# A vision-transformer kernel: expert blocks gathered by token lists instead of scattered into padded rows

## The chip, the cores and the metric

The kernel runs on one core of one Trainium2 chip. The metric is the device time of one execution in microseconds (us); lower is better. A core has five engines that run their own instruction streams and meet only at semaphores: PE (TensorE, matrix products), DVE (VectorE), ACT (ScalarE), POOL (GpSimd, which also prepares the DMAs that it issues) and SP (SyncE, here a queue of DMAs).

## The reference

A wavelet stage turns images of 8 x 256 x 256 into tokens, an attention layer follows, and then a layer of eight experts. Only the last one is touched. There are 2048 tokens of 256 numbers; each token goes to exactly one expert, the one with the largest router logit:

```python
logits = jnp.einsum('bsd,de->bse', x, router_w) + router_b
top1 = jnp.argmax(jax.nn.softmax(logits, axis=-1), axis=-1)
out = jnp.zeros_like(x)
for i in range(8):
    h = jnp.einsum('bsd,df->bsf', x, w1[i]) + b1[i]      # 256 -> 2048
    a, g = jnp.split(h, 2, axis=-1)
    y = jnp.einsum('bsh,hd->bsd', a * jax.nn.sigmoid(g), w2[i]) + b2[i]
    out = out + jnp.where((top1 == i)[..., None], y, 0.0)
h = h + out          # x above is the layer norm of h
```

## The kernel before

Three stages follow one another: `tokens_stage`, `attention_stage` and `feed_forward_stage` (from line 976). In the last one 128 tokens make a tile (16 tiles) and four tiles a group (NG = 4 groups). A row of `xh` holds, for one token, the normalised values, the values of h and, in a last word, the token's number.

**Routing.** For each group, PE projects the attention output, DVE adds it to h and takes the statistics (`normalise`), ACT normalises, PE turns the tile and multiplies by the router's weights. DVE's `choose(g)` makes `hot` (0/1, which expert) and the running count per expert; PE's `rank(g)` counts with 0/1 matrices how many tokens of the same expert stand before each; DVE's `place(g)` reads off the token's slot. The order on DVE is written out: in round g come the additions and norms of group g, `choose(g-1)`, `place(g-2)`; the last `place(3)` follows the total count (L1343 on PE).

**Sorting the tokens.** Every expert owns a region of 2176 rows in the DRAM tensor `xs_scratch`. POOL scatters each tile to its slots with an indirect DMA (L1213, 16 of them). SP writes 128 rows of padding behind the last token of each expert (L1161, 8 DMAs, at a row number read from `pad_i`) and one spare block (L1166). DVE then works out, in a row of small dependent steps (L1617 to L1648), which expert and which start row each of the 23 blocks of 128 rows has: `block_i`, `row_i`. Each step waits for the one before.

**The blocks.** POOL waits for all of this (L1230 to L1232) and loads blocks 0 and 1 with a plain DMA of 128 successive rows (L1220, `load_block`). Then the engines run through 23 blocks k. The products are made from three pairs of high and low parts. ACT makes the high parts (`w1_parts` L1465, `w2_parts` L1471), DVE the low part of w1 (`w1_rest`, L1661), POOL that of w2 (L1243, halves 0 and 1). Between its two halves POOL sends the result of block k-1 (L1225, an indirect DMA to the token's rows) and loads block k+2 (L1220). PE makes `hidden(k, 0)`, the second half of block k-1, `hidden(k, 1)` and so on (L1364). DVE's `rows_out` (L1681, `yo`) adds h. Two experts' weights fit in SBUF; SP loads the next expert when the last block of an older one has its low parts (L1169, L1170: waits for DVE's `w1_low` and POOL's `w2_low`), and ACT waits for it through a small `relay` DMA.

The order that matters in POOL's loop is this:

```python
if half == 0:
    if k:
        send_block(k - 1)
    if k + 2 < BLOCKS:
        if k >= 2:
            pool.wait_ge(y_sent[k % 2], 16 * (k // 2))
        load_block(k + 2)
```

## Time and profile before

| what | value |
|---|---|
| median of 3 runs | 916.54 us (914.18 to 918.75) |
| time of the profiled execution | 919.82 us |
| its span, first to last instruction | 918.2 us |
| mean granted TensorE clock | 0.867 of 2.4 GHz |
| PE busy | 667.9 us (73%) |
| DVE busy | 574.0 us (63%) |
| ACT busy | 389.8 us (42%) |
| POOL busy | 315.6 us (34%) |

The span is 1.6 us shorter than the time of the same execution. The busy shares are means over very different stretches: the feed-forward stage begins at about 498 us, its routing runs until 570 us, its block loop from 599 us to the end. A row of a timeline gives start, duration, engine, line, operation and shapes; in brackets stands how long the engine had been idle before and what released it. "x4" merges four instructions, and their common duration is from the first start to the last end.

### The profile page before, as it was taken

To read this page: it belongs to the slowest core of one execution; us is meant where nothing else is said; L and a number is where in the kernel's file an instruction comes from. 1 tells how busy PE (TensorE), PEld (TensorE's weight loads), DVE (VectorE), ACT (ScalarE), POOL (GpSimd) and SP (SyncE) were. 2 spreads that over 40 slices of the span, in tenths; PEclk is the share of its full clock that TensorE was granted. 3 is DMA by queue.
4 is the path that set the end of the run, shared out by engine and by line. 5 is a ranking of instruction groups with operands and counts; after the bars stand their busy time and mean duration, and the time that the engine had idled before them with its cause. 6 is when DMAs were issued, how large, how long until landed. Compare 5 with 4: busy or idle time off the path is not lost. (4 is left out here: it accounts for less than half of the span.)

```text
span 918.2 us, 15537 instructions
## 1 busy us (share of the span) xinstructions
PE 667.9 (73%) x5864; PEld 504.7 (55%) x5864; DVE 574.0 (63%) x922; ACT 389.8 (42%) x607; POOL 315.6 (34%) x328
## 2 busy tenths in 40 slices
PE   0026915987866899688885576089799799999994
PEld 0013414975654689566664465056566566666663
DVE  6886505777766037699911455358668578787781
ACT  0052300644433345255531244056646466666661
POOL 5202403013213410512124504334544445555554
PEclk9999766579888885799999676589989899999999
DMA  9104494115354410422213903800444234231000
GB/s 230 43 0 157 134 135 124 34 30 93 72 80 64 87 31 1 136 73 70 54 42 107 361 5 127 171 25 18 172 164 148 60 141 170 98 106 30 26 21 1
DMA packets 42049, 83.61 MB, mean 91 GB/s; under 512 B 8629, under 2 KB 28687, under 8 KB 39288
## 3 DMA queue, kind: packets, MB, share of 16 engines
q1 hardware_dynamic: 34968, 62.92, 25.3%
q0 software_dynamic: 7008, 19.69, 8.4%
q8 instruction: 48, 0.79, 0.4%
q14 instruction: 25, 0.20, 0.1%
HBM read 64.28 MB, written 19.23 MB: 91 GB/s over the span
## 5 line engine op out<-in xcount | busy, mean ns | idle before, releaser
L1364 PE MATMUL psum<-w1p,xt 128*128 128x512 f32 x552 | 155.7, 419 | 24.1 <-DVE xt L1668 24.1
L1661 DVE TENSOR_TENSOR w1p<-w1s,w1p 128x2048 fp32r<-128x2048 f32 x46 | 129.2, 2810 | 46.3 <-ACT w1p L1465 46.3
L1364 PEld LDWEIGHTS psum<-w1p,xt 128*128 128x128 f32 x552 | 100.8, 196 | 57.0 <-DVE xt L1668 28.2
L919 DVE TENSOR_REDUCE negm<-ps_attn 128x2 bf16<-128x512 f32 x128 | 83.3, 686 | 43.4 <-PE ps_attn L691 42.8
L1243 POOL TENSOR_TENSOR w2p<-w2s,w2p 128x1024 fp32r<-128x1024 f32 x46 | 109.4, 2378 | 0.0
L1465 ACT ACTIVATE w1p<-w1s 128x2048 fp32r (+1 forms) x46 | 88.2, 1920 | 13.6 <-DMA relay<-in_router_b 10.1
L636 POOL COPY q<-mrow 8x1024 bf16<-8x1024 bf16 x32 | 33.2, 1037 | 175.3 <-ACT mrow L842 175.2
L927 DVE TENSOR_TENSOR st<-ps_attn,st 128x512 f32<-128x512 f32 x128 | 81.7, 684 | 6.6 <-PE ps_attn L713 6.5
L689 PE MATMUL ps_attn<-k,q 96*128 96x256 bf16 x256 | 70.8, 305 | 18.0 <-DMA k<-k_scratch 17.0
L1364 PE MATMUL psum<-w2p,ut 128*128 128x256 f32 x552 | 77.0, 289 | 4.3 <-POOL w2p L1243 3.5
L848 ACT ACTIVATE st<-st 128x1024 f32<-128x1024 f32 x64 | 67.8, 1060 | 27.4 <-DVE st L927 27.4
L909 DVE COPY st<-ps_attn 128x512 f32<-128x512 f32 x64 | 44.3, 692 | 45.5 <-PE ps_attn L675 45.5
L1462 ACT ACTIVATE eg<-psum 128x512 f32<-128x512 f32 x46 | 27.5, 598 | 105.5 <-PE psum L1377 105.5
L1364 PEld LDWEIGHTS psum<-w2p,ut 128*128 128x128 f32 x552 | 68.8, 191 | 5.4 <-issue 5.3
L691 PE MATMUL ps_attn<-ident_h,st 128*128 128x128 bf16 x512 | 70.7, 239 | 0.0
L691 PEld LDWEIGHTS ps_attn<-ident_h,st 128*128 128x128 bf16 x512 | 61.5, 120 | 3.9
L675 PE MATMUL ps_attn<-q,e_full 96*128 96x128 bf16 x512 | 57.2, 289 | 5.6 <-DVE k L589 5.6
L675 PEld LDWEIGHTS ps_attn<-q,e_full 96*128 96x128 bf16 x512 | 56.8, 123 | 6.0 <-issue 6.0
L833 ACT ACTIVATE st<-ps_attn 128x512 f32<-128x512 f32 x64 | 38.1, 597 | 36.6 <-PE ps_attn L675 36.6
L713 PE MATMUL ps_attn<-q,k 104*128 104x128 bf16 x512 | 47.0, 225 | 7.7 <-POOL q L636 3.8
L1225 POOL DMA_INDIRECT out<-yo,xb x23 | 25.6, 1115 | 77.3 <-DVE yo L1681 77.2
L268 POOL TENSOR_TENSOR parts<-rest,parts 128x512 bf16<-128x512 f32 x16 | 18.5, 1155 | 95.2 <-DVE parts L378 95.2
(213 smaller groups left out, 1141.1 us busy)
## 6 DMA issues: line engine op xcount, KB each, us to landing
w1s<-in_w SPq DMA_DIRECT2D x8, 2048.0 KB, 7.8
k<-k_scratch SPq DMA_DIRECT2D x192, 64.0 KB, 2.3
w2s<-in_w SPq DMA_DIRECT2D x8, 1024.0 KB, 10.7
xb<-xs_scratch POOLq DMA_DIRECT2D x23, 256.5 KB, 3.0
rpv<-in_ext_v POOLq DMA_DIRECT2D x32, 128.0 KB, 2.7
q_scratch<-parts SPq DMA_DIRECT2D x8, 384.0 KB, 4.9
k_scratch<-parts SPq DMA_DIRECT2D x8, 384.0 KB, 5.2
q<-q_scratch SPq DMA_DIRECT2D x6, 512.0 KB, 17.7
```

The lines of the kernel that those rows point to most:

```text
L675: ins = pe.matmul(ps[:, bank, j * NB:(j + 1) * NB], e_full[:, at:at + P], q2[0:STACK, :, :, q, :], start=True, stop=True)
L689: pe.matmul(out, q2[0:STACK, u, b // 2, :, b % 2], k2[0:STACK, u % KSLOTS, b, :], start=True, stop=False)
L691: ins = pe.matmul(out[:, c * P:(c + 1) * P], s_high[:, c, u, b // 2, :, b % 2, 1], ident_h[:, :], start=False, stop=(c == KC - 1))
L713: ins = pe.matmul(ps[:, 4 + f % 2, j * WQ:(j + 1) * WQ], k2[0:STACK + B, u % KSLOTS, b, c * P:(c + 1) * P], q2[:, u, b // 2, :, b % 2], st ...
L848: act.activation(part, part, ACT.Exp, scale=SCALE).then_inc(raised, 1)
L909: dve.tensor_copy(st[:, 1, :, :, QG * g:QG * (g + 1), :].rearrange("p h b q i -> p (h b) q i"), ps[:, 2 * (g % 2) + 1, :].rearrange("p (q ...
L919: dve.tensor_reduce(negm[:, n % 2, 2 * pair:2 * pair + 2], ps[:, pair, :].rearrange("p (b k) -> p b k", b=2), AX.X, ALU.max, negate=True). ...
L927: dve.tensor_tensor(part, ps[:, 4 + f % 2, :].rearrange("p (b i q) -> p b q i", b=2, i=2), part, ALU.add).then_inc(added, 1)
L1243: pool.tensor_tensor(w2p[1][:, half, :, :], w2s[:, bass.ds(e % WSLOTS, 1), half * HC:(half + 1) * HC, :].rearrange("p o c n -> p (o c) n") ...
L1364: pe.matmul(out, x[a][c], w[b][c], start=(start and i == 0 and c == 0), stop=False)
L1465: act.activation(w1p[0][:, half, :, :, :], w1s[:, bass.ds(e % WSLOTS, 1), :, :].rearrange("p o c (a h n) -> p (o c) a h n", a=2, h=HALVES) ...
L1661: dve.tensor_tensor(w1p[1][:, half, :, :, :], w1s[:, bass.ds(e % WSLOTS, 1), :, :].rearrange("p o c (a h n) -> p (o c) a h n", a=2, h=HALV ...
```

## The change

The rows of `xh` lose their last word (512 numbers instead of 513) and are written in token order by SP to `rows_scratch`, one DMA a group, as soon as the group is normalised. The scatter, the padding, the spare block, `pad_i`, `row_i` and `spare_i` are gone. Instead each block gets a list of 128 token numbers, `block_ids`. It is a product: `where` holds, for each token, a 0/1 row that says at which of the 128 places of its block it stands, times the token's number in two parts; `found` says in which of the 23 blocks it stands. 32 products on PE (two parts, 16 tiles) sum up the number at every place of every block. A place without a token becomes a number out of range, which the indirect DMAs skip. `where` lies in the memory of `eg` and `u`. `load_block` is now an indirect DMA that gathers by the list, `send_block` scatters by the same list. POOL clears the four block buffers once.

```diff
-ROW = 2 * D + 1
+ROW = 2 * D
@@ sync (SP)
-            sp.wait_ge(pads_ready, 1)
-            for e in range(EXPERTS):
-                at = sp.value_load(pad_i[0:1, e:e + 1], min_val=0, max_val=EXPERTS * CAP - P)
-                sp.dma_start(xs_dram[bass.ds(at, P), :], pad[:, :]).then_inc(pad_sent, 16)
-
+            for g in range(NG):
+                sp.wait_ge(normed, LN_GROUP * (g + 1))
+                sp.dma_start(rows_of(rows_dram, g), xh[:, LN_GROUP * g:LN_GROUP * (g + 1), :]).then_inc(rows_sent, 16)
             sp.wait_ge(blocks_ready, 1)
...
@@ gpsimd (POOL)
-            pool.memset(ones_f[:, :], 1.0).then_inc(made, 1)
-            pool.memset(pad[:, :], 0.0).then_inc(made, 1)
-            pool.iota(xh[:, :, 2 * D].bitcast(I32), pattern=[[P, NWIN], [S, B]], base=0, channel_multiplier=1
-                      ).then_inc(made, 1)
-            pool.iota(pad[:, 2 * D:2 * D + 1].bitcast(I32), pattern=[[1, 1]], base=NOWHERE, channel_multiplier=0
-                      ).then_inc(made, 1)
...
+            for i in range(XSLOTS):
+                pool.memset(xb[i][:, :], 0.0).then_inc(xb_clear, 1)
...
-                at = pool.value_load(row_i[0:1, k:k + 1], min_val=0, max_val=EXPERTS * CAP)
-                pool.dma_start(xb[k % XSLOTS][:, :], xs_dram[bass.ds(at, P), :]).then_inc(xb_in[k % XSLOTS], 16)
+                pool.indirect_dma_start(xb[k % XSLOTS][:, :], None, rows_dram,
+                                        bass.IndirectOffsetOnAxis(block_ids[:, k:k + 1].bitcast(U32), 0),
+                                        bounds_check=TOK - 1, oob_is_err=False).then_inc(xb_in[k % XSLOTS], 16)
...
-            pool.wait_ge(scattered, 16 * TT)
-            pool.wait_ge(pad_sent, 16 * EXPERTS)
+            pool.wait_ge(rows_sent, 16 * NG)
+            pool.wait_ge(ids_ready, 1)
@@ tensor (PE)
-                pe.matmul(at.rearrange("p (t e) -> p t e", e=EXPERTS), ones_f[:, :],
-                          expert_row[0:1, :].unsqueeze(1).broadcast_to([1, LN_GROUP, EXPERTS]), start=False, stop=True
+            pe.wait_ge(slots_ready, NG)
+            pe.wait_ge(filled, 1)
+            for part in range(2):
+                for i in range(TT):
+                    ins = pe.matmul(psum[:, 5, 32:32 + BLOCKS], where[part][:, i, :], found[:, i, :],
+                                    start=(part == 0 and i == 0), stop=(part == 1 and i == TT - 1))
+            ins.then_inc(sought, 1)
@@ vector (DVE), place(g)
-                dve.tensor_copy(slot[:, t], slot_f[:, t]).then_inc(slots_ready, 1)
+                follow(dve.tensor_tensor(far[:, :, :], slot_f[:, t].unsqueeze(2).broadcast_to([P, LN_GROUP, TT - 1]),
+                                         thresh[:, 1:TT].unsqueeze(1).broadcast_to([P, LN_GROUP, TT - 1]), ALU.is_ge))
+                follow(dve.tensor_reduce(place_f[:, 0, t], far[:, :, :], AX.X, ALU.add))
+                follow(dve.scalar_tensor_tensor(place_f[:, 1, t], place_f[:, 0, t], -float(P), slot_f[:, t],
+                                                ALU.mult, ALU.add))
...
+                for i in range(t.start, t.stop):
+                    counted_step(dve.tensor_scalar(where[0][:, i, :], within, place_f[:, 1, i:i + 1], row_no_f,
+                                                   ALU.is_equal, ALU.mult))
+                    ins = dve.tensor_scalar(where[1][:, i, :], within, place_f[:, 1, i:i + 1],
+                                            float(P * (2 * (i % B) + i // B + 1)), ALU.is_equal, ALU.mult)
...
+            dve.wait_ge(sought, 1)
+            ids = psum[:, 5, 32:32 + BLOCKS]
+            follow(dve.tensor_scalar(ids_f[:, :], ids, 0.5, float(NOWHERE), ALU.is_lt, ALU.mult))
+            dve.scalar_tensor_tensor(block_ids[:, :], ids, -float(P), ids_f[:, :], ALU.add, ALU.add
+                                     ).then_inc(ids_ready, 1)
```

Order of the instructions, from the two programs. On POOL, in block k = 2 of the loop before (`row_i` holds the start rows of the blocks):

```order
L1237 TENSOR_LOAD block_i
L1237 ISA x2
L1241 TENSOR_TENSOR idle_p<-idle_p 1x1 [waits w2_high]
L1243 ISA
L1243 TENSOR_TENSOR w2p<-w2s,w2p 128x1024
L1225 DMA out<-yo,xb 2048x256 [waits y_out]
L1219 TENSOR_LOAD row_i [waits y_sent0]
L1219 ISA x2
L1220 ISA
L1220 DMA xb<-xs_scratch 128x513
```

and in the same block after the change:

```order
L1237 TENSOR_LOAD block_i
L1237 ISA x2
L1241 TENSOR_TENSOR idle_p<-idle_p 1x1 [waits w2_high]
L1243 ISA
L1243 TENSOR_TENSOR w2p<-w2s,w2p 128x1024
L1224 DMA out<-yo,block_ids 2048x256 [waits y_out]
L1217 DMA xb<-rows_scratch,block_ids 128x512 [waits y_sent0]
```

The load stays at its place, behind the send and ahead of the second half of w2's low part; it takes its addresses from `block_ids` and no longer from a register. On DVE, the end of the routing before, from the total count on:

```order
L1617 TENSOR_TENSOR past<-psum,floats 128x8 [waits counted]
L1618 CAST pad_i<-past 128x8 [waits step]
L1593 TENSOR_TENSOR placed<-psum,hot 128x32 [waits ranked]
L1595 TENSOR_REDUCE slot_f<-placed 128x4 [waits step]
L1596 CAST slot<-slot_f 128x4 [waits step]
L1620 TENSOR_TENSOR over<-psum,floats 128x8x15
L1622 TENSOR_REDUCE past<-over 128x8 [waits step]
```

and after the change, from the last of the wide steps of `place(3)` to the lists and the first low part of w1 (`at_first`, `turn`, `found` say in which block a token stands):

```order
L1616 TENSOR_SCALAR u<-floats,place_f 128x128
L1649 TENSOR_TENSOR at_first<-hot,first 128x128
L1651 TENSOR_REDUCE turn<-at_first 128x16 [waits step]
L1652 TENSOR_TENSOR turn<-turn,place_f 128x16 [waits step]
L1653 TENSOR_TENSOR found<-turn,floats 128x368 [waits step]
L1656 CAST start_i<-first 128x8
L1657 TENSOR_TENSOR later<-first,floats 128x161
L1659 TENSOR_REDUCE block_f<-later 128x23 [waits step]
L1660 CAST block_i<-block_f 128x23 [waits step]
L1664 TENSOR_SCALAR ids_f<-psum 128x23 [waits sought]
L1665 SCALAR_TENSOR_TENSOR block_ids<-psum,ids_f 128x23 [waits step]
L1679 TENSOR_TENSOR w1p<-w1s,w1p 128x2048 [waits w1_high,blocks_ready]
```

The first of these rows is the last of eight wide steps that each `place` now has (L1614 and L1616, in turn); they stand ahead of what follows. The wait for PE's 32 products (`sought`) stands ahead of `w1_rest` of block 0.

## Rows read from the trace of the kernel before

**Rows 1.** The page: its first line.

```profile
span 918.2 us, 15537 instructions
```

**Rows 2.** The chain of waits, 570 to 600 us (start, duration, what).

```profile
569.50 0.18 DVE slot L1596
...
580.67 11.91 DMA xs_scratch<-pad
...
594.23 3.39 DMA xb<-xs_scratch
...
598.92 0.44 DVE xt L1668
```

**Rows 3.** The timeline of POOL, 569 to 600 us.

```profile
576.41 0.97 POOL L1213 DMA_INDIRECT xs_scratch<-xh,slot  x1 [0.30 <-issue]
577.68 2.19 POOL L1213 DMA_INDIRECT xs_scratch<-xh,slot  x1 [0.30 <-issue]
...
594.23 0.58 POOL L1220 DMA_DIRECT2D xb<-xs_scratch  x1 [12.08 <-issue]
```

**Rows 4.** The timeline of SP, the whole stage.

```profile
529.45 1.73 SPq L1144 DMA_DIRECT2D relay<-in_router_b  x2
```

**Rows 5.** The chain of waits, 500 to 509 us.

```profile
501.61 0.14 POOL ones_f L1181
...
502.79 0.47 POOL pad L1184
...
503.76 0.12 POOL xh L1191
...
504.01 0.13 POOL pad L1195
```

**Rows 6.** The timeline of DVE, 557 to 577 us.

```profile
557.04 1.41 DVE L1549 BATCH_NORM_STATS2 stats<-xh 128x6 f32<-128x256 f32 x4
...
567.19 0.19 DVE L1575 TENSOR_TENSOR logits<-psum,rb 128x32 f32<-128x32 f32 x1 [4.30 <-PE psum L1300]
...
570.02 0.17 DVE L1617 TENSOR_TENSOR past<-psum,floats 128x8 f32<-128x8 f32 x1 [0.35 <-PE psum L1343]
...
571.36 0.28 DVE L1620 TENSOR_TENSOR over<-psum,floats 128x120 f32<-128x120 f32 x1
...
574.00 0.33 DVE L1635 TENSOR_TENSOR later<-past,floats 128x161 f32<-128x161 f32 x1
...
576.73 4.49 DVE L1661 TENSOR_TENSOR w1p<-w1s,w1p 128x2048 fp32r<-128x2048 f32 x2
```

**Rows 7.** The timeline of PE and its weight loads, at 159 and 570 us.

```profile
159.09 5.17 PE L675 MATMUL ps_attn<-q,e_full 96*128 96x128 bf16 x45 [5.62 <-DVE k L589]
...
569.94 0.16 PEld L1315 LDWEIGHTS psum<-hot,ones 128*128 128x128 bf16 x3
```

**Rows 8.** The timeline of the block loop, 754 to 890 us, four engines.

```profile
754.85 0.41 DVE L1681 TENSOR_TENSOR yo<-psum,xb 128x256 f32<-128x256 f32 x1
756.11 1.23 POOL L1225 DMA_INDIRECT out<-yo,xb  x1 [3.33 <-DVE yo L1681]
757.33 0.58 POOL L1220 DMA_DIRECT2D xb<-xs_scratch  x1
758.06 2.39 POOL L1243 TENSOR_TENSOR w2p<-w2s,w2p 128x1024 fp32r<-128x1024 f32 x1
758.87 3.72 DVE L1661 TENSOR_TENSOR w1p<-w1s,w1p 128x2048 fp32r<-128x2048 f32 x1 [1.12 <-ACT w1p L1465]
764.04 1.66 PE L1364 MATMUL psum<-w1p,xt 128*128 128x512 f32 x6 [0.63 <-DVE xt L1668]
765.26 2.33 DVE L1661 TENSOR_TENSOR w1p<-w1s,w1p 128x2048 fp32r<-128x2048 f32 x1 [0.67 <-ACT w1p L1465]
...
889.98 1.66 PE L1364 MATMUL psum<-w1p,xt 128*128 128x512 f32 x6 [0.62 <-DVE xt L1668]
```

**Rows 9.** The instructions of L1225: count, min/median/max ns, first and last start.

```profile
L1225 POOL DMA_INDIRECT out<-yo,xb x23: 993/1125/1278, 629.0 to 910.6; - x23
```

More of the change, by code:

```diff
@@ L986, in feed_forward_stage @@
         xh = sb("xh", [P, TT, ROW])
-        pad = sb("pad", [P, ROW])
+        block_ids = sb("block_ids", [P, BLOCKS], I32)
+        found = sb("found", [P, TT, BLOCKS], BF16)
+        far = sb("far", [P, LN_GROUP, TT - 1])
+        ints2 = sb("ints2", [P, P + 1 + 2 * EXPERTS * EXPERTS], I32)
+        floats2 = sb("floats2", [P, P + 1 + 2 * EXPERTS * EXPERTS])
+        earlier = sb("earlier", [P, EXPERTS, EXPERTS])
+        before = sb("before", [P, EXPERTS, EXPERTS])
+        first = sb("first", [P, EXPERTS])
+        at_first = sb("at_first", [P, TT, EXPERTS])
+        turn = sb("turn", [P, TT])
+        place_f = sb("place_f", [P, 2, TT])
+        ids_f = sb("ids_f", [P, BLOCKS])
         xb = [sb(f"xb{i}", [P, ROW]) for i in range(XSLOTS)]
@@ L1102, in feed_forward_stage @@
         y_sent = [sem(f"y_sent{i}") for i in range(2)]
-        iota8, expert_row = floats[:, 0:EXPERTS], floats[:, EXPERTS:2 * EXPERTS]
+        iota8 = floats[:, 0:EXPERTS]
+        where = [a[:, :, :].rearrange("p a n -> p (a n)").bitcast(BF16).rearrange("p (i r) -> p i r", r=P) for a in (eg, u)]
+        within, row_no_f = floats2[:, 0:P], floats2[:, P:P + 1]
         thresh = floats[:, 2 * EXPERTS:2 * EXPERTS + EXPERTS * TT]
@@ L1531, in split_biases @@
                 dve.wait_ge(bias_in, 32)
[L1532 removed]
+                dve.wait_ge(made, 11)
                 follow(dve.tensor_copy(pick[:, :, :], pick_f))
@@ L1616, in _ @@
             counts = psum[:, 5, 0:EXPERTS]
-            follow(dve.tensor_tensor(past[:, 1, :], counts, expert_row, ALU.add))
-            dve.tensor_copy(pad_i[:, :], past[:, 1, :]).then_inc(pads_ready, 1)
-            place(NG - 1)
             follow(dve.tensor_tensor(over[:, :, 0:TT - 1], counts.unsqueeze(2).broadcast_to([P, EXPERTS, TT - 1]),
                                      thresh.rearrange("p (e t) -> p e t", e=EXPERTS)[:, :, 1:], ALU.is_gt))
-            follow(dve.tensor_reduce(past[:, 1, :], over[:, :, 0:TT - 1], AX.X, ALU.add))
@@ L1623, in _ @@
-            follow(dve.tensor_scalar(past[:, 0, :], past[:, 1, :], 1.0, None, ALU.add))
-            at, shift = 0, 1
-            while shift < EXPERTS:
-                follow(dve.tensor_copy(past[:, at + 1, 0:shift], past[:, at, 0:shift]))
-                follow(dve.tensor_tensor(past[:, at + 1, shift:], past[:, at, shift:], past[:, at, 0:EXPERTS - shift],
-                                         ALU.add))
-                at, shift = at + 1, 2 * shift
-            first = past[:, 4, :]
-            follow(dve.tensor_tensor(first, past[:, at, :], past[:, 0, :], ALU.subtract))
@@ L1632, in _ @@
-            follow(dve.tensor_copy(start_i[:, :], first))
-            follow(dve.tensor_scalar(past[:, 5, :], past[:, 0, :], -float(P), float(CAP), ALU.mult, ALU.add))
+            follow(dve.tensor_reduce(past[:, 0, :], over[:, :, 0:TT - 1], AX.X, ALU.add))
+            follow(dve.scalar_tensor_tensor(before[:, :, :], past[:, 0, :].unsqueeze(1).broadcast_to([P, EXPERTS, EXPERTS]),
+                                            1.0, earlier[:, :, :], ALU.add, ALU.mult))
+            follow(dve.tensor_reduce(first[:, :], before[:, :, :], AX.X, ALU.add))
@@ new lines, in _ @@
+            place(NG - 1)
+            hot_all = hot[:, :, :, :].rearrange("p g t e -> p (g t) e")
+            follow(dve.tensor_tensor(at_first[:, :, :], hot_all, first[:, :].unsqueeze(1).broadcast_to([P, TT, EXPERTS]),
+                                     ALU.mult))
+            follow(dve.tensor_reduce(turn[:, :], at_first[:, :, :], AX.X, ALU.add))
+            follow(dve.tensor_tensor(turn[:, :], turn[:, :], place_f[:, 0, :], ALU.add))
+            dve.tensor_tensor(found[:, :, :], turn[:, :].unsqueeze(2).broadcast_to([P, TT, BLOCKS]),
+                              block_no.unsqueeze(1).broadcast_to([P, TT, BLOCKS]), ALU.is_equal).then_inc(filled, 1)
@@ L1635, in _ @@
+            counted_step(dve.tensor_copy(start_i[:, :], first[:, :]))
             follow(dve.tensor_tensor(later[:, :, :], first[:, 1:].unsqueeze(1).broadcast_to([P, BLOCKS, EXPERTS - 1]),
```

82 lines of the change are left out of this document (36 added, 46 removed).

## The prediction, on record before the changed kernel ran

> **What bounds the kernel now.** I read the page first, for the span [rows 1] and for the time of the same execution, 919.82 us. Then I read the chain of waits around the one long hole in front of the block loop, the timelines of the engines there, and last the timeline of one block in the middle of the loop.
>
> The hole is plain in the chain [rows 2]. The last slots of group 2 are ready at 569.68. The first block's tokens are ready for TensorE (DVE's `xt`) at 598.92 + 0.44 = 599.36. The 30 us between are mostly DMA: the last padding DMA takes 11.91 us from 580.67 to land at 592.58, because the scatter and the padding queue up behind one another, and then the load of block 0 takes 3.39 us from its start. DVE's own small steps end at 576.7, where `w1_rest` starts [rows 6], so the arithmetic is not what is waited for.
>
> In the loop the wait is another one, and it decides how much of a gain is kept. Look at one block [rows 8]: the low part of w1 on DVE starts at 758.87 and takes 3.72 us, though the same operation takes 2.33 us at 765.26. It overlaps POOL's low part of w2, which started before it, at 758.06, and ends at 760.45. DVE ends at 762.59, that is 2.14 us after POOL. So the one that starts first runs, and the other does nearly all its work afterwards. After DVE's w1 come the gate and `xt`, and PE starts the next block at 764.04 after 0.63 us of idling for `xt`. POOL's w2 in turn started late because it stands behind the send (start 756.11) and the load (757.33, 0.58 us), which began with `yo` at 754.85. POOL is only a third busy, but this stretch of it is on the path of the loop.
>
> **The change, part by part.** I follow the path from the set-up to the first `xt`, in the times of this execution.
>
> *Set-up.* The chain runs through POOL's constants at 500 to 508 us [rows 5]. Four that leave it cost 0.14 + 0.47 + 0.12 + 0.13 = 0.86 us; the new constants stand behind the ones that DVE waits for. I take -0.84 us; the bounds are -0.86 and 0 (where a DMA of the biases would be late instead).
>
> *Groups 0 to 2.* Every `place` loses one 0.17 us step and gets three small steps and eight wide ones of 128 elements. Small dependent steps follow at their duration plus 0.03 us (0.28 at 571.36, the next one at 571.67). I put `far`, 60 elements, and its sum at 0.25 us each (between 0.17 for 8 elements and 0.28 for 120) and the third at 0.20: 0.70 us. Of wide independent steps the nearest row is the four statistics in 1.41 us [rows 6]: 0.35 us each for 256 elements, or 0.21 for 128 at about 1.05 ns an element (the slope from 0.28 for 120 to 0.33 for 161 is 1.2). Eight cost 1.68 us; bounds 0.14 (two elements at a time) and 0.30 each (no overlap). For group 1 the 4.30 us of idle time in front of 567.19 hides all 2.4 us; group 0 has a conversion of 257 elements more and is hidden by gaps of about 2 us between the additions, of which each waits for PE; if not, about 1 us more.
>
> *From group 2 to the lists.* The step that was at 569.50 starts at 568.66. Then: 0.70, the eight 1.68, 0.35 for the way to PE and back (569.67 to 570.02), the sums over the counts 0.31 + 0.32 + 0.25 + 0.25 = 1.13, `place(3)` 0.22 + 0.22 + 0.70 = 1.14 and its eight 1.68. That is 575.34. Then `at_first`, `turn` twice, and `found` with 368 elements (0.33 + 207 x 1.04 ns = 0.55): 1.38, so 576.72.
>
> *32 products on PE.* Moving 23 columns, each with its own 128 x 128 bf16 weights. Three such loads take 0.16 us together, and the slowest steady stream of bf16 products is 45 in 5.17 us, 0.115 each, with 128 columns [rows 7]. I take 0.05, near the first row, since few columns move: 1.6 us, plus 0.3 for the start, the end and the semaphore. Bounds: 0.03 and 0.115 each, 1.0 to 3.7. Then two steps of 0.20: `block_ids` is ready at 579.1.
>
> The row has three loads in 0.16 us. The Trainium skill (TensorE: Matmul & The Clock Gate, LDWEIGHTS) says that a load takes its number of columns over 1.2 ns, 107 ns here; by that the products would take 3.4 us, an estimate from the page, and the loop would start 1.8 us later than in my sum.
>
> *SP.* It is through with its relays at 531.2 [rows 4], so each group's rows (1 MB) are written as soon as they are normalised, the last at about 563; at the 100 to 200 GB/s of the routing they have landed by 573, ahead of the lists. I price this at 0. The 9 padding DMAs and 16 scatters go.
>
> *First gather.* POOL starts 0.3 us after the lists, 579.4. An indirect DMA takes POOL 0.97 us, but 2.19 us where DVE's `w1_rest` runs beside it [rows 3], and it runs here too: both are released by the lists. Landing is 3.39 - 0.58 = 2.8 us after POOL is done. Tokens are there at 579.4 + 2.19 + 2.8 = 584.4; without the stretch 1.2 us sooner. `w1_rest` (4.49 us for two) ends at 583.6 and is covered. From tokens to `xt` it takes 599.36 - 597.62 = 1.74: 586.1. **The loop starts 13.3 us sooner.** With all the bounds together: 1.4 + 2.1 + 0.84 less makes 9.0, and 1.1 + 0.6 + 1.2 more makes 16.2.
>
> While DVE's w1 ran, POOL's DMA took 2.19 us. The Trainium skill (SBUF — State Buffer, Who interferes with whom) says that the later of the two waits until the earlier is done; if DVE were first, POOL would need 2.25 + 0.97 = 3.2 us and the loop would begin 1.0 us later.
>
> *The loop.* Each load is now an indirect DMA. The like of it in the loop is L1225: 0.99 to 1.28, median 1.13 us [rows 9]. Two in a row on POOL have a gap of 0.30 [rows 3]; a plain load behind L1225 has none. So w2 starts later by 1.1 + 0.3 - 0.58 = 0.8 us; bounds 0.97 - 0.58 = 0.4 and 1.28 + 0.3 - 0.58 = 1.0. Behind it on POOL are the low part of w2 and the next send; DVE's w1 waits for the first, and SP's load of the next expert too. What does it cost? `yo`, which starts the leg on POOL, comes out of the ACT-DVE sequence of the block before, and the leg decides the start of the next PE block. So the circle through POOL closes over two blocks, and holds one load: each second block start moves by 0.8 us, the blocks between by the circle of their own. PE's waits for `xt` of 0.6 us stand from 764.04 to 889.98, 10 steps of 12.59 us, so there is no slack to eat. Counted through all 23 blocks, with the steps that wait for weights (they too hang on POOL's w2), 10 such delays add up at the last block: 10 x 0.8 = **8.0 us back**, bounds 4 and 10. POOL's w2 would then start 0.4 us later in its block and still ahead of DVE's w1 (0.81 us behind it now), so the order stays.
>
> **Sum.** -13.3 + 8.0 = -5.3 us. The profiled execution would take 914.5 us. It lay 3.3 us above the median of the runs shown, 916.54, so I forecast 911.2. The two bounds are -16.2 + 4 = -12.2 and -9.0 + 10 = +1.0, 904 to 918.
>
> **Rivals.**
> A. *The gather costs nothing in the loop.* POOL is idle for 3.33 us ahead of each send, and could look free. Against it speaks that DVE ends 2.14 us after POOL in the block shown. Time: 916.5 - 13.3 = 903.2. Chance 0.14.
> B. *The gather is stretched in the loop as well.* Place: POOL between send and w2, beside DVE's operations. If each gather takes the 2.19 us of the row at 577.68, a load costs 2.19 + 0.30 - 0.58 = 1.91 more, ten of them 19.1, and the kernel is slower: 916.5 - 13.3 + 19.1 = 922.3. It breaks even at 1.33 us more per load and is slower by 0.5% from 1.79. Against it: none of 23 sends at the same place took over 1.28 [rows 9], and the gather should end before w1 starts. Chance 0.10.
> C. *The lists come late.* Wide steps at 0.30, products at 0.115 and no gain in the set-up leave a start 9.0 us sooner, and the loop takes 8 back: 915.5, no change. For it speaks that nothing like a wide step with a per-token operand stands in this trace. Chance 0.16.
> The forecast has 0.60.
>
> **Range and chances.** A measurement of this kernel tells changes above about 0.5%, 4.6 us, from none. The forecast's own range is 907 to 916; a bit over half of it (0.36) is faster by more than 0.5%, the rest (0.24) within. A adds 0.14 to faster, C 0.14 to same and 0.02 to slower, B 0.10 to slower. So faster 0.50, same 0.38, slower 0.12. The range that holds 8 in 10 goes from just under A to just under B: 902 to 920.
>
> **What would show it.** (1) No long DMA in the chain ahead of the loop; first `xt` done at about 586, between 583 and 590. (2) The eight wide steps at 0.21 us spacing, the 32 products in 1.6 us. (3) The first gather stretched to about 2.2 us on POOL. (4) In the loop, POOL's step from the start of the load to the start of w2 at 1.5 instead of 0.73 us, DVE's w1 still ending 2.1 us after POOL's w2, the PE step at 13.0 instead of 12.59, PE's wait for `xt` at 1.0 instead of 0.6. I am wrong if the PE step stays at 12.6 (A), if gathers in the loop take over 2 us (B), or if the lists are ready after 583 (C).

## The result

The changed kernel takes 940.38 us (median of 4 runs, 936.13 to 942.18) and the kernel before 917.64 us (4 runs, 914.18 to 923.65) in the same comparison: a ratio of 1.023, 95% interval 1.017 to 1.030. It is slower by about 23 us. The prediction was 911.2 us, range 902 to 920, with a chance of 0.12 for slower. It was wrong, in sign too. Two executions further below, one with the delay of 500 elements and one with that of 600, fell into a slower state of the chip, and the times and ratios leave them out.

The profiled execution of the changed kernel took 940.89 us, with a span of 939.1 us. Its page, beside that of the kernel before, says that DVE is busier (606.7 us for 574.0) and PE too (686.3 us for 667.9), with the mean granted clock down from 0.867 to 0.849 of full speed. The two groups of the page that changed most (busy us, mean ns, idle before it and its releaser):

```profile
L1370 PE MATMUL psum<-w1p,xt 128*128 128x512 f32 x552 | 172.5, 454 | 35.9 <-DVE xt L1686 35.9
L1672 DVE TENSOR_SCALAR eg<-eg 128x512 f32<-128x512 f32 x46 | 58.7, 1275 | 52.4 <-ACT eg L1468 52.0
```

In the kernel before, the same two groups read:

```profile
L1364 PE MATMUL psum<-w1p,xt 128*128 128x512 f32 x552 | 155.7, 419 | 24.1 <-DVE xt L1668 24.1
L1654 DVE TENSOR_SCALAR eg<-eg 128x512 f32<-128x512 f32 x46 | 27.8, 605 | 30.1 <-ACT eg L1462 30.1
```

The products have become slower, PE waits longer for `xt`, and one small DVE step, the gate (0.5 x tanh + 0.5), takes twice its time on the mean. Three stretches tell where: the one ahead of the loop, the loop, and one period of the loop (two blocks).

```profile
core 0: us, PE busy (x) PEld busy (x) DVE busy (x) ACT busy (x) POOL busy (x), PEclk, DMA share, GB/s
569.00:585.00 16.00, 2.09 (x40) 1.55 (x40) 12.35 (x36) 0.45 (x2) 4.03 (x2) 0.50 0.12 33
585.00:939.00 354.00, 303.03 (x1447) 212.21 (x1447) 248.55 (x228) 185.38 (x205) 166.94 (x136) 0.90 0.21 70
749.42:779.98 30.56, 26.58 (x126) 18.74 (x126) 23.82 (x21) 16.30 (x18) 14.48 (x12) 0.89 0.34 122
```

And of the kernel before the loop and a period of it:

```profile
core 0: us, PE busy (x) PEld busy (x) DVE busy (x) ACT busy (x) POOL busy (x), PEclk, DMA share, GB/s
599.00:918.00 319.00, 282.36 (x1447) 201.28 (x1447) 225.78 (x228) 184.69 (x205) 156.57 (x136) 0.97 0.25 84
751.46:776.62 25.16, 24.09 (x126) 17.20 (x126) 20.14 (x21) 16.21 (x19) 13.47 (x13) 1.00 0.44 155
```

In this pair of traces the loop starts 14.3 us sooner (585.0 for 599.4), a little more than forecast. Then it takes 354.0 us in place of 319.0. Of these 35.0 us PE is busy for 20.7 (303.03 - 282.36, with 1447 records in both) and idle for 14.3. The busy part goes with the clock: 0.90 for 0.97 of full speed in the loop.

Of the 14.3 us not all belong to the change. The experiments below leave the part ahead of the loop as it is, or nearly so, and their traces show how far its end moves by itself. In the nine executions with the old front the loop starts at 591.9 to 599.4 us, in the eight with the new one at 580.8 to 586.2; the medians, 595.0 and 584.3, are 10.6 us apart. The profiled execution of the kernel before has the latest start of its nine, so the cost of the loop is to be set against some 11 us of gain rather than 14.

The stretch of the start, with the lists made by products:

```profile
575.59 0.54 DVE L1653 TENSOR_TENSOR found<-turn,floats 128x368 bf16<-128x368 f32 x1
576.27 0.58 PE L1348 MATMUL psum<-found,eg 128*128 128x23 bf16 x16 [5.42 <-DVE found L1653]
576.70 0.58 PE L1348 MATMUL psum<-found,u 128*128 128x23 bf16 x16
577.54 0.18 DVE L1665 SCALAR_TENSOR_TENSOR block_ids<-psum,ids_f 128x23 int32<-128x23 f32 x1
577.64 4.48 DVE L1679 TENSOR_TENSOR w1p<-w1s,w1p 128x2048 fp32r<-128x2048 f32 x2
578.67 2.27 POOL L1217 DMA_INDIRECT xb<-rows_scratch,block_ids  x1 [60.34 <-DVE block_ids L1665]
583.41 0.66 PE L1361 MATMUL psum<-ident,xb 128*128 128x128 f32 x2 [6.12 <-DMA xb<-rows_scratch,block_ids]
584.58 0.42 DVE L1686 TENSOR_TENSOR xt<-psum,xt 128x256 fp32r<-128x256 f32 x1 [2.46 <-ACT xt L1483]
```

The loss is in the loop, and it repeats every two blocks. This is half of such a period, to be read beside [rows 8]:

```profile
769.22 1.02 POOL L1224 DMA_INDIRECT out<-yo,block_ids  x1 [3.31 <-DVE yo L1699]
770.54 1.01 POOL L1217 DMA_INDIRECT xb<-rows_scratch,block_ids  x1 [0.30 <-issue]
771.22 5.03 DVE L1679 TENSOR_TENSOR w1p<-w1s,w1p 128x2048 fp32r<-128x2048 f32 x1 [1.11 <-ACT w1p L1471]
771.73 2.37 POOL L1243 TENSOR_TENSOR w2p<-w2s,w2p 128x1024 fp32r<-128x1024 f32 x1
775.75 0.54 POOL L1241 TENSOR_TENSOR idle_p<-idle_p 1x1 f32<-1x1 f32 x1 [1.66 <-ACT w2p L1477]
776.17 2.70 DVE L1672 TENSOR_SCALAR eg<-eg 128x512 f32<-128x512 f32 x1
776.25 2.33 POOL L1243 TENSOR_TENSOR w2p<-w2s,w2p 128x1024 fp32r<-128x1024 f32 x1
778.91 0.69 DVE L1676 TENSOR_TENSOR u<-psum,eg 128x512 f32<-128x512 f32 x1
779.51 0.41 DVE L1686 TENSOR_TENSOR xt<-psum,xt 128x256 fp32r<-128x256 f32 x1
```

Send, gather, the second half of w2, and DVE's w1 ending 2.15 us after it (776.25 for 774.10): this is as forecast, but for the start of w2, which stands 0.51 us behind that of w1 and not ahead. By then ACT has also released the first half of w2 of the next block, and POOL starts it at 776.25, just as DVE comes to the gate at 776.17. The gate takes 2.70 us instead of 0.41 and ends when w2 has ended, 778.58, plus 0.29. After it come `u` and `xt`, and PE starts its next block 3.72 us late:

```profile
779.98 2.93 PE L1370 MATMUL psum<-w1p,xt 128*128 128x512 f32 x6 [3.72 <-DVE xt L1686]
783.38 2.74 PE L1370 MATMUL psum<-w1p,xt 128*128 128x512 f32 x6
```

Six such products take 1.66 us elsewhere. The granted clock was 1.00 while PE worked ahead of the wait, and 0.50, the lower of the two levels (1.2 GHz), behind it:

```profile
768.50:776.30 7.80, 7.72 (x45) 5.91 (x45) 6.66 (x5) 4.78 (x7) 5.09 (x6) 1.00 0.07 23
779.98:785.50 5.52, 5.52 (x12) 3.66 (x13) 3.08 (x3) 0.00 (x0) 1.31 (x2) 0.50 0.03 7
```

The sum closes: a pair of blocks takes 30.56 us (749.42 to 779.98) for 25.16 before (751.46 to 776.62), which is 5.40 more. For the same 126 records PE is busy for 26.58 us instead of 24.09, 2.49 more, nearly all in the two groups of products behind the wait at its start (2.93 and 2.67 for 1.66 each). It is idle for 3.98 us instead of 1.07, 2.91 more: one wait of 3.72 stands where each block had one of 0.3 to 0.7. Waits of 3.3 to 3.7 us for `xt` stand nine times in the loop of the changed kernel. Before there were two long ones, of 5.1 and 5.8 us, both in blocks that had waited for weights, and both with the gate held for 2.71 us.

### The profile page after: what moved, and what is told of

Its sections match the earlier page's. It is cut to its first block and busy times, and to the rows that moved or that the text cites. A ratio compares the mean times of both kernels' runs of the same rounds, so it can differ in the third digit from the quotient of the medians.

```text
span 939.1 us, 15461 instructions
## 1 busy us (share of the span) xinstructions
PE 686.3 (73%) x5888; PEld 514.5 (55%) x5888; DVE 606.7 (65%) x954; ACT 390.5 (42%) x607; POOL 314.7 (34%) x316
## 5 line engine op out<-in xcount | busy, mean ns | idle before, releaser
L1370 PE MATMUL psum<-w1p,xt 128*128 128x512 f32 x552 | 172.5, 454 | 35.9 <-DVE xt L1686 35.9
L1370 PEld LDWEIGHTS psum<-w1p,xt 128*128 128x128 f32 x552 | 111.4, 216 | 73.1 <-DVE xt L1686 38.8
L1679 DVE TENSOR_TENSOR w1p<-w1s,w1p 128x2048 fp32r<-128x2048 f32 x46 | 122.0, 2654 | 36.3 <-ACT w1p L1471 35.9
L1672 DVE TENSOR_SCALAR eg<-eg 128x512 f32<-128x512 f32 x46 | 58.7, 1275 | 52.4 <-ACT eg L1468 52.0
L1224 POOL DMA_INDIRECT out<-yo,block_ids x23 | 23.8, 1034 | 91.2 <-DVE yo L1699 87.4
```

Source lines behind the costliest of these rows:

```text
L1370: pe.matmul(out, x[a][c], w[b][c], start=(start and i == 0 and c == 0), stop=False)
L1672: dve.tensor_scalar(eg[:, half, :], eg[:, half, :], 0.5, 0.5, ALU.mult, ALU.add).then_inc(gate_step, 1)
L1679: dve.tensor_tensor(w1p[1][:, half, :, :, :], w1s[:, bass.ds(e % WSLOTS, 1), :, :].rearrange("p o c (a h n) -> p (o c) a h n", a=2, h=HALV ...
```

## The experiments

The theory, H1: the longer load on POOL makes DVE's gate come so late that it meets POOL's next w2; the gate is held, PE waits and is then granted the lower clock. The rivals: H2, the gather itself costs (it holds DVE's w1, or its descriptors are slow); H3, the tokens land late; H4, the loop that starts 14 us sooner falls into a bad phase, whatever the load is. "Loop" below is the time from the first product of w1 to the end of the span, in the profiled execution: 318.8 us before, 354.0 in the changed kernel. Where 95% intervals stand, they are of the ratio to the kernel before.

**1. The changed kernel with a plain load.** This kernel leaves out the gathering: it loads rows of the wrong tokens and serves for its time alone. (The edit is cut; the wait for `blocks_ready` also moves ahead of the first two loads.)

```
-                pool.indirect_dma_start(xb[k % XSLOTS][:, :], None, rows_dram,
-                                        bass.IndirectOffsetOnAxis(block_ids[:, k:k + 1].bitcast(U32), 0),
-                                        bounds_check=TOK - 1, oob_is_err=False).then_inc(xb_in[k % XSLOTS], 16)
+                at = pool.value_load(block_i[0:1, k:k + 1], min_val=0, max_val=EXPERTS - 1) * P
+                pool.dma_start(xb[k % XSLOTS][:, :], rows_dram[bass.ds(at, P), :]).then_inc(xb_in[k % XSLOTS], 16)
```

> The changed kernel, but each block's load is a plain DMA of 128 successive rows instead of an indirect one. The rows that arrive are the wrong tokens, so this kernel leaves out the gathering; lists, block plan and everything else stay. H1 (the longer load pushes POOL's next w2 into DVE's gate step, and PE then waits and slows down): the load is short again, the 3.7 us waits of PE for `xt` in every second block go, the loop takes 319 us as before, plus nothing, and the time is about 903 us. H4 (the loop that starts 14 us sooner falls into the bad pattern by its phase, whatever the load is): waits and granted clock stay as in the changed kernel, 940 us. H3 (tokens land late): same as H1, but PE would have to be seen waiting for the landing of the loads in the changed kernel in most blocks.

Measured: 902.62 us, ratio 0.983 (0.978 to 0.988), loop 317.2 us. The gate group is back at 599 ns on the mean. H4 falls: the same early start (583.2 us) with a short load is 15 us faster than the kernel before. The whole loss in the loop comes with the load.

**2. The kernel before with a delay behind the load.** Nothing of the change is in it, only POOL time of the size that the gather adds. H2, H3 and H4 are all absent from it.

```
                             load_block(k + 2)
+                        pool.memset(xh[:, 0:2, 0:380], 0.0)
```

> The kernel before the change with a memset of 760 elements (about 0.75 us of POOL) behind each plain load, ahead of the second half of w2: the delay that the indirect load brought, and nothing of the change itself. H1: the same pattern appears, PE waits of 3 to 4 us for `xt` in every second block and granted clock 0.90 in the loop, loop 350 us, time about 950 us. H2 and H4 (something of the gather, or the early start): only the delay itself, 8 us or less, time 917 to 925 us.

Measured: 948.26 us, ratio 1.033 (1.027 to 1.038), loop 351.6 us. The memset holds POOL up for 0.70 us. The rows repeat those of the changed kernel to within a few hundredths:

```profile
804.12 2.71 DVE L1655 TENSOR_SCALAR eg<-eg 128x512 f32<-128x512 f32 x1
804.20 2.34 POOL L1243 TENSOR_TENSOR w2p<-w2s,w2p 128x1024 fp32r<-128x1024 f32 x1
806.86 0.69 DVE L1659 TENSOR_TENSOR u<-psum,eg 128x512 f32<-128x512 f32 x1
807.47 0.41 DVE L1669 TENSOR_TENSOR xt<-psum,xt 128x256 fp32r<-128x256 f32 x1
807.94 1.66 PE L1365 MATMUL psum<-w1p,xt 128*128 128x512 f32 x4 [3.58 <-DVE xt L1669]
```

So a delay of this size is enough for the loss; that the load is an indirect DMA is not needed. H2 and H3 fall as its cause.

**3. The changed kernel, POOL waits for the gate.** The gathers and their place stay; only the meeting of gate and w2 is taken away.

```
                     pool.wait_ge(w2_high, HALVES * k + half + 1)
+                    if half == 0:
+                        pool.wait_ge(gate_step, HALVES * k + 2)
```

> The changed kernel with one more wait: POOL starts the first half of w2 of a block only when DVE has done the gate step of the same block's second half. The gathers stay. H1: the gate takes 0.4 us again in place of 2.7, the 3.7 us waits of PE go, the granted clock of the loop is back at 0.96 or so, loop 320 to 328 us, time 905 to 913 us. H2 (the indirect load itself holds DVE's w1 back or lands late): DVE's w1 still takes 5 us and PE still waits about 3 us, time above 930 us.

Measured: 917.04 us, ratio 0.998 (0.995 to 1.002), loop 330.9 us. It is the effect that H1 forecast, though the time is 4 us above its range: 23 us of the loss go, the loop's granted clock is 0.95, and the gate group's mean is 499 ns. What stays is a steady step of 13.4 us, each block alike, against 12.6 before: the load's 0.8 us, now in every block, since with this wait POOL's and DVE's work close a circle over one block:

```profile
760.75 4.53 DVE L1680 TENSOR_TENSOR w1p<-w1s,w1p 128x2048 fp32r<-128x2048 f32 x1 [1.11 <-ACT w1p L1472]
765.21 0.41 DVE L1673 TENSOR_SCALAR eg<-eg 128x512 f32<-128x512 f32 x1
765.77 0.18 POOL L1242 TENSOR_TENSOR idle_p<-idle_p 1x1 f32<-1x1 f32 x1 [2.64 <-DVE eg L1673]
```

DVE's w1 is still 4.5 us long, so the cheap waits of 0.9 to 1.5 us for `xt` in this steady stretch come with the load (and the new wait), and the dear ones of 3.7 us from the gate. Two long waits of PE are left in this kernel, 3.32 us at 681.8 and 2.99 us at 711.1. No gate is held ahead of them (0.42 us each); there ACT had waited for weights. The granted clock of the 4 us behind them was 0.65 and 0.50 all the same, so the slower products go with the wait and not with the gate.

**4. The changed kernel without the gate step.** u = (tanh + 1) x psum in one operation that reads PSUM, and the factor 0.5 on the copies of the turned units.

```
-                dve.tensor_scalar(eg[:, half, :], eg[:, half, :], 0.5, 0.5, ALU.mult, ALU.add).then_inc(gate_step, 1)
-                dve.wait_ge(gate_step, n)
-                dve.tensor_tensor(u[:, half, :], psum[:, 2 * half, :], eg[:, half, :], ALU.mult).then_inc(gated, 1)
+                dve.scalar_tensor_tensor(u[:, half, :], eg[:, half, :], 1.0, psum[:, 2 * half, :], ALU.add, ALU.mult
+                                         ).then_inc(gated, 1)
... (the factor 0.5 in units_out on ACT and units_rest on DVE)
```

> The changed kernel without DVE's gate step: u = (tanh + 1) x psum in the one operation that reads PSUM anyhow, and the factor 0.5 is put on the copies of the turned units. The load stays where it is. H1 (it is the gate step, from SBUF to SBUF, that POOL's w2 holds up): nothing is left to be held, the 3.7 us waits go, time 900 to 915 us. If any DVE operation at that place is held by POOL's w2, `u` takes 2.9 us in the gate's place and the time stays at 935 to 940 us.

Measured: 903.37 us, ratio 0.986 (0.981 to 0.991), loop 319.9 us: 37 us faster than the changed kernel. `u` stays short at the very place where the gate was held:

```profile
752.95 5.04 DVE L1679 TENSOR_TENSOR w1p<-w1s,w1p 128x2048 fp32r<-128x2048 f32 x1 [1.57 <-ACT w1p L1471]
757.48 0.56 POOL L1241 TENSOR_TENSOR idle_p<-idle_p 1x1 f32<-1x1 f32 x1 [1.64 <-ACT w2p L1477]
757.91 0.67 DVE L1675 SCALAR_TENSOR_TENSOR u<-eg,psum 128x512 f32<-128x512 f32 x1
758.00 2.38 POOL L1243 TENSOR_TENSOR w2p<-w2s,w2p 128x1024 fp32r<-128x1024 f32 x1
```

w1 is as late as it was and w2 starts within 0.1 us of `u`, and yet `u` takes 0.67 us. So what is held is the gate's operation from SBUF to SBUF, and not every operation of DVE at this place.

**5 and 6. The fold in the kernel before, and with the delay.** They ask whether the fold is worth 37 us by itself, and what the delay costs where no gate can be held.

> The kernel before the change without DVE's gate step, as in the experiment on the changed kernel. It says what the fold is worth where the pattern is rare: two waits of 5 to 6 us after waits for weights, and one DVE step of 0.4 us on the path of each second block. 905 to 915 us. The fold in the changed kernel was worth 37 us; if that were a gain of the fold as such and not of the pattern, the same 37 us would come here, 881 us.

> The kernel before the change with the 760-element memset behind each load and without the gate step. The memset alone cost 31 us. H1: without a gate step to be held the delay costs 0 to 12 us against the folded kernel without the memset, 910 to 922 us. If the delay costs by itself, about 31 us more than the folded kernel: 935 to 945 us.

Measured: the folded kernel before takes 908.40 us (ratio 0.989, 0.986 to 0.993), loop 310.1 us; with the delay it takes 915.35 us (0.997, 0.994 to 0.9995), loop 321.0 us. The fold alone is worth 10 us (its two longest waits for `xt` are 2.7 and 2.5 us, for 5.8 and 5.1), and the delay of 0.70 us costs 7 us with the fold and 31 without. Both came out as H1 said. Set beside experiment 4 they also say what the change is worth in a kernel without a gate step: 903.4 for 908.4 us, from two comparisons on different chips. In the traces the loop starts 14.1 us sooner (580.8 for 594.9, the new front's earliest start beside a middling one of the old) and takes 9.8 us more (319.9 for 310.1).

**7 to 11. How much delay it takes.** The kernel before with smaller memsets.

> The kernel before the change with a memset of 200 elements (0.2 us) behind each load. The delay of 0.77 us cost 31 us. A threshold (H1: nothing happens until POOL's w2 is late by the 0.38 us that it starts behind DVE's gate step): only the delay itself in each block or each second one, 2 to 5 us, time 919 to 923 us, and the gate step still 0.4 us in nearly all blocks. If the cost goes with the delay (a line through 0 and 31 us): 8 us, 926 us, with PE waits of 1.3 us or so everywhere.

> The kernel before the change with a memset of 400 elements (about 0.4 us) behind each load. Memsets of 200 elements cost nothing that could be told (0.27%, interval 0 to 0.5%), 760 elements 31 us. H1 (the margin of 0.38 us): just beyond it, so the gate step is held in many blocks and the time is 935 to 945 us. If the cost goes with the delay beyond about 0.2 us: 31 x 0.2 / 0.57 = 11 us, 929 us.

> The kernel before the change with a memset of 500 elements (0.5 us) behind each load. With 400 elements the gate step was held in 1 pair of blocks more than without, and the steps of the undisturbed blocks were 12.85 us for 12.57; with 760 nearly every pair of blocks took 30.5 us instead of 25.1. H1 with a threshold of its own between 0.4 and 0.77: each pair of blocks is either near 26 us or near 30.5, and the time goes up in such jumps. Here most pairs still near 26: 926 to 934 us. Rival (cost in proportion): every pair takes a bit more, 27 to 28 us, time 934 us.

> The same with 600 elements (0.6 us). H1: pairs of 26 and of 30.5 us and none between; where the 30.5 are the rule the time is 940 to 950 us, where they are not 928 to 934 us. Rival: pairs of 28 us, time 939 us.

> The same with 680 elements (0.69 us). H1: the pattern of 760 elements, pairs of 30.5 us, 940 to 948 us. Rival: pairs of 29 us, 943 us.

| elements | delay, us | time, us | ratio (95%) | loop, us | gate held 2 us or more | waits for `xt` of 3.4 us or more |
|---|---|---|---|---|---|---|
| none | - | 917.6 | 1 | 318.8 | 2 | 2 |
| 200 | 0.23 | 919.5 | 1.003 (1.000 to 1.005) | 321.4 | 2 | 2 |
| 400 | 0.40 | 927.6 | 1.011 (1.006 to 1.016) | 326.6 | 4 | 3 |
| 500 | 0.48 | 927.4 | 1.006 (1.002 to 1.009) | 327.3 | 5 | 3 |
| 600 | 0.56 | 947.3 | 1.032 (1.028 to 1.037) | 339.4 | 6 | 5 |
| 680 | 0.63 | 952.1 | 1.035 (1.031 to 1.038) | 350.1 | 13 | 8 |
| 760 | 0.70 | 948.3 | 1.033 (1.027 to 1.038) | 351.6 | 13 | 8 |

The delay is the median time from the start of the memset to the start of the next instruction on POOL. The loop is that of one execution, the time a median; the profiled execution of 600 elements was the fastest of its kernel (938.3 us, the others 947 and 950), so its loop is short for its row.

A cost in proportion is out: between 0.48 and 0.56 us of delay the time goes up by 20 us. The run with 600 elements has both kinds of period in it: from 697 to 773 us a pair of blocks takes 30.5 to 30.7 us, with held gates, and from 842 us on, with none, 25.8 to 26.2. But the threshold that I had put on record, 0.38 us, was wrong: the run with 400 elements came out at the rival's number (927.6 us; forecast 935 to 945, rival 929). With 680 elements the time, 952.1 us, lies 4 us above the range. The rows of the kernel before show where the 0.38 came from. This is the gate in [rows 8]'s block:

```profile
762.52 0.41 DVE L1654 TENSOR_SCALAR eg<-eg 128x512 f32<-128x512 f32 x1
762.90 0.18 POOL L1241 TENSOR_TENSOR idle_p<-idle_p 1x1 f32<-1x1 f32 x1 [2.46 <-ACT w2p L1471]
763.06 2.38 POOL L1243 TENSOR_TENSOR w2p<-w2s,w2p 128x1024 fp32r<-128x1024 f32 x1
```

`idle_p`, an operation of one element that stands ahead of each w2 on POOL, begins 0.38 us behind the gate and w2 0.54 us behind it. I had taken the first distance for the delay that the gate can bear. The second would fit, as it lies between the last delay that does not fall over and the first that does, but the start of w2 does not tell the two cases apart. At 500 elements the gate gets through, 0.10 us ahead of w2:

```profile
831.12 0.19 POOL L1241 TENSOR_TENSOR idle_p<-idle_p 1x1 f32<-1x1 f32 x1 [2.01 <-ACT w2p L1472]
831.19 0.41 DVE L1655 TENSOR_SCALAR eg<-eg 128x512 f32<-128x512 f32 x1
831.29 2.55 POOL L1243 TENSOR_TENSOR w2p<-w2s,w2p 128x1024 fp32r<-128x1024 f32 x1
```

The gate of the changed kernel that was held also starts 0.08 us ahead of w2 (776.17 for 776.25). What differs is how far ahead of the gate `idle_p` begins: 0.07 us here, 0.42 there. Over all the gates of these kernels that stand within 0.5 us of an `idle_p` which w1 has made wait, the gate got through wherever `idle_p` began up to 0.17 us ahead of it. Of those with `idle_p` 0.20 to 0.5 us ahead, all but three were held for 2.7 us. In the changed kernel the nine gates held in this way have `idle_p` 0.28 to 0.42 us ahead of them. So from 0.38 us behind to 0.20 us ahead it takes a shift of about 0.58 us, near the 0.56 at which the kernel first falls over. It is no sharp threshold: in the kernel before the distance of 0.38 itself varies from 0.19 to 0.50 us in the even part of the loop. No run takes `idle_p` away, so whether it or w2 has to be ahead stays open.

**12. The load behind both halves of w2.**

```
-                        if k + 2 < BLOCKS:
-                            if k >= 2:
-                                pool.wait_ge(y_sent[k % 2], 16 * (k // 2))
-                            load_block(k + 2)
+                if k + 2 < BLOCKS:
+                    if k >= 2:
+                        pool.wait_ge(y_sent[k % 2], 16 * (k // 2))
+                    load_block(k + 2)
```

> The changed kernel with the load of block k+2 moved behind the second half of w2 of block k. H1: the second half of w2 starts 1.3 us sooner than before the change was made (no load ahead of it), DVE's w1 ends sooner, and POOL's gather stands where POOL else is idle for 3 us, though it now is ahead of the next block's first half of w2 and pushes that away from the gate: loop at or under 319 us, time 895 to 905 us. H2: the gather beside DVE's w1 costs as much here, and the time stays above 925 us.

Measured: 976.88 us, ratio 1.062 (1.057 to 1.068), loop 392.3 us, the worst of all, where 895 to 905 was expected. The tokens were late, and the gate was still held for 2 us or more eleven times, though PE waited over 0.4 us for `xt` only in the first two blocks. POOL came to the gather only at 814.05, it took 2.90 us there, and PE stood until 819.37:

```profile
814.05 2.90 POOL L1217 DMA_INDIRECT xb<-rows_scratch,block_ids  x1 [0.16 <-issue]
819.37 0.69 PE L1360 MATMUL psum<-ident,xb 128*128 128x128 f32 x2 [4.45 <-DMA xb<-rows_scratch,block_ids]
```

PE's waits for tokens in the loop are 70 us, in 19 waits. I had asked where POOL is idle and not when the tokens are needed.

**13. The same place, but block k+3 is loaded.** It tells late tokens from the place as such. Three blocks are loaded ahead of the loop, and the wait for `y_sent` goes.

> The changed kernel with the load behind the second half of w2, as in the experiment that took 977 us, but of block k+3 instead of k+2, three blocks loaded ahead of the loop. If the 977 us came from tokens that landed too late (PE waited 70 us for them), those waits go and the time is 890 to 905 us. If a gather at that place on POOL is what costs (it took 1.9 us on the mean there), the time stays above 940 us.

Measured: 905.55 us, ratio 0.987 (0.982 to 0.992), loop 318.8 us; 0.6 us above the range, and PE waits for tokens only once, for the first block. The gathers are still long (median 2.90 us) and the loop is as long as that of the kernel before. It was the tokens.

**14 and 15. The load ahead of the send, and this with the fold.** POOL is idle for 3.3 us ahead of each send. The buffer that block k+2 loads into last held block k-2, and it is free by then, because POOL's send of block k-2 has waited for the `yo` of that block; so the wait for `y_sent` goes too.

```
                     if half == 0:
+                        if k + 2 < BLOCKS:
+                            load_block(k + 2)
                         if k:
                             send_block(k - 1)
-                        if k + 2 < BLOCKS:
-                            if k >= 2:
-                                pool.wait_ge(y_sent[k % 2], 16 * (k // 2))
-                            load_block(k + 2)
```

> The changed kernel with each load of the loop moved ahead of the send of the block before, into the idle time that POOL has there (3.3 us in the timeline), so that nothing stands between send and the second half of w2 any more. Same gathers, same work. H1: w2 starts 1.3 us sooner than in the changed kernel and about 0.6 us sooner than in the kernel before, the gate is not blocked, PE's 3.7 us waits go, even if each gather is stretched to 2.2 us beside DVE's w1; loop 300 to 319 us, time 885 to 903 us. If indirect loads as such cost the loop (H2), time stays above 915 us.

> Both edits in one: the load ahead of the send, and no gate step. H1: at least as fast as the better of the two, 880 to 900 us.

Measured: 903.11 us (ratio 0.982, 0.977 to 0.988; the range ended at 903), loop 316.9 us; and with the fold 895.78 us (ratio 0.977, 0.973 to 0.980), loop 307.4 us. The second is the fastest kernel of the study, 22 us under the kernel before and 45 under the changed one, with the gathers kept. In it the gather is nearly three times as long as in the loop of the changed kernel and the loop is still the shortest of all:

```profile
753.03 2.34 DVE L1676 TENSOR_TENSOR w1p<-w1s,w1p 128x2048 fp32r<-128x2048 f32 x1 [1.23 <-ACT w1p L1468]
753.38 2.91 POOL L1217 DMA_INDIRECT xb<-rows_scratch,block_ids  x1
756.59 1.01 POOL L1224 DMA_INDIRECT out<-yo,block_ids  x1 [0.31 <-issue]
757.76 2.38 POOL L1243 TENSOR_TENSOR w2p<-w2s,w2p 128x1024 fp32r<-128x1024 f32 x1
```

## Why the prediction was wrong

*The start: right as a whole, with one term that no run shows.* Forecast 13.3 us sooner, measured 14.3 in this pair of traces and 10.6 between the medians of all, with 9.0 to 16.2 as bounds. Its terms, in the order of the sum:

- The set-up: forecast 0.84, at most 0.86. In this pair the step at 569.28 starts at 567.47, 1.8 us sooner. But over all traces it starts at 563.1 to 569.3 us with the old set-up and at 563.2 to 568.5 with the new one (medians 566.1 and 566.8). A gain from the set-up is not shown; the 1.8 us are scatter of what lies ahead, and luck where they bring the start near the forecast. From this step to the loop it was 30.1 us and is 17.6 (28.4 to 31.0 and 16.7 to 17.7 over all traces): 12.5 us gained, where the rest of my sum says 12.4.
- Wide steps: eight in 1.90 us, some 0.23 apart, for 1.68 and 0.21.
- The 32 products took 1.01 us (576.27 to 577.28), 0.03 each, for 0.05: the lower of the two bounds. The Trainium skill (TensorE: Matmul & The Clock Gate, LDWEIGHTS) has a formula that gives 107 ns for such a load; the trace disagrees, with 0.51 us for a group of 16 loads.
- The lists were ready at 577.72 for 579.1. POOL then began 0.95 us after them instead of 0.3, and its gather took 2.27 us for 2.19.

*The load term: right in size, where it stands alone.* From the end of the send to the start of w2 it is now 1.49 us for 0.73, that is 0.76 more for 0.8. DVE's w1 still ends 2.15 us behind POOL's w2. Where no gate step is in the way, ten such delays were to cost 8.0 us, and the gathers cost 9.8 us of loop (experiments 4 and 5), the delay of 0.70 us 10.9 (experiment 6). They are not ten equal delays: in the even stretch near the end a pair takes 25.4 us for 24.8, 0.6 more, and the first block alone 1.75 us more (26.20 for 24.45). Start and load together are -4.3 us in those traces and -5.0 in the medians, for the -5.3 of my sum; so close an agreement is in part luck.

*The step that failed: "so the order stays".* I looked at the order of POOL's second half of w2 and DVE's w1, and said that w2 would still start ahead. It does not: w2 starts at 771.73, 0.51 us behind w1 at 771.22, where it was 0.81 us ahead. That POOL nevertheless went first and w1 ended 2.15 us behind it was luck. And I did not look at the next pair on the same two engines. In the kernel before, POOL's `idle_p` and the next half of w2 begin 0.38 and 0.54 us behind the gate. DVE's w1 moves with the load's delay, since it ends 2.15 us behind w2, and the gate with it. POOL's next half is released by ACT, whose copy of w2 stands behind its copy of the turned tokens and so hangs on PE, not on DVE's w1. So the gate comes 0.8 us later against POOL: `idle_p` begins 0.42 us ahead of it (775.75 for 776.17), and the gate is held. The forecast's "each second block start moves by 0.8 us" became 5.4 us in a pair of blocks. The trace before already held the price, in two places. This is one, with the wait of PE behind it:

```profile
662.50 2.71 DVE L1654 TENSOR_SCALAR eg<-eg 128x512 f32<-128x512 f32 x1
662.59 2.33 POOL L1243 TENSOR_TENSOR w2p<-w2s,w2p 128x1024 fp32r<-128x1024 f32 x1
666.33 1.22 PE L1364 MATMUL psum<-w1p,xt 128*128 128x512 f32 x2 [5.13 <-DVE xt L1668]
```

*The step that followed from it: PE.* I priced a wait of PE at its length. In a pair of blocks 2.9 us more of waiting came with 2.5 us more of busy time, at a granted clock of 0.50 behind the wait. Over the loop the busy part is 20.7 of the 35 us.

*The rivals.* B had the sign, but neither its place nor its mechanism: the gathers in the loop took 1.01 us and were not stretched. A (903.2 us) is what experiment 1 and, by another way, experiments 13 and 14 gave. C's late lists did not come. None of my rivals was the held gate.

*What I would do now.* For a delay on one of two engines that hold each other up, write down every pair of operations of theirs in a period, with the distance between the two starts, and not only the pair next to the edit. Small operations in the queue ahead of the long one count too, as `idle_p` did, and the price of a lost race is the whole operation that gets in ahead (2.3 us), not the delay. The Trainium skill (SBUF — State Buffer, Who interferes with whom) has `tensor_scalar` among the operations of DVE that can take the ports shared with GpSimd, and says that whichever is issued first keeps the other fully out. The first part agrees with the runs: the gate takes 2.70 us beside w2 and 0.41 without it, and `u`, which has one input in PSUM, 0.67 beside it. The second does not, by the starts in the records: the held gate starts 0.08 us ahead of w2, and another of the changed kernel, at 633.91, came while a gather ran (633.09 to 634.10) and was held for 3.05 us, until after a w2 that starts only at 634.27. Read against each DVE row of a period, the first part would have pointed at the gate.

## What to carry over

Moving work into an engine's idle time needs three looks: what is queued behind it, when its result is needed, and which operations of the neighbour engine lie within its new reach. A short step from SBUF to SBUF on DVE beside long ones on POOL is a risk that its mean duration only hints at (605 ns in the kernel before, where an undisturbed gate takes 0.41 us); folding it into an operation that reads PSUM removed both its time and the race. And where a change is judged by its mean cost, try a pure delay of the same size in the old kernel: it cost one run and separated the mechanism from everything else that the change did.

## What the runs showed of the hardware

- A gather on POOL beside DVE's w1 waits for it: in the fastest kernel it ends 0.92 us after w1 does (756.29 for 755.37), about what it takes alone, 1.01. The 2.27 us at the start are the same thing: w1's first half ends at 579.92, and the gather at 580.94. A plain load is not held: in experiment 1 the two at the start took 0.62 and 0.55 us beside the same w1. I had read the 2.19 us of [rows 3] as stretching; it is waiting, so its cost depends on how much of w1 is left.
- The other way round DVE's w1, issued at 771.22 while a gather ran, was passed by `idle_p` and w2, which started later, at 771.58 and 771.73. It then took 5.03 us and ended 2.15 us behind w2; alone it takes 2.28. The held gate did the same: it starts at 776.17, and w2, which starts at 776.25, went ahead. I have no run that says why.
- The granted clock was 1.00 ahead of PE's wait of 3.72 us, 0.50 for the 5.5 us behind it and 1.00 again from 786.50. In the 4 us behind the eight others of 3.3 to 3.7 us it was 0.50 six times, 0.57 and 0.61. Behind the waits of 0.6 us before, and of 0.9 to 1.9 in experiment 3, six products took 1.66 us as always.
- A POOL memset of 128 x 500 elements has a duration of 0.55 us in the records, but the next instruction starts 0.48 us after it; for 200 elements it is 0.30 and 0.23. For a delay the second number is the right one.
